# A two-layer transformer block on eight cores: the last down tile of the table decode packed, and a new order of steps

**Profile.** How to read it: one execution, slowest core, us unless ns; L and a number is a source line. 1 busy time by engine, 2 the same in 40 slices (tenths; PEclk the granted TensorE clock), 3 DMA queues, 4 the chain that set the end, 5 groups by cost and what they waited for, 6 DMA issues and landing times.

```text
span 214.7 us, 4496 instructions; the slowest of 8 cores (211.8 to 214.7 us)
## 1 busy us (share of the span) xinstructions
PE 185.2 (86%) x1670; PEld 160.8 (75%) x1670; DVE 156.9 (73%) x285; ACT 128.7 (60%) x222; POOL 95.8 (45%) x98
## 2 busy tenths in 40 slices
PE   2282598789999979998999898799998999999993
PEld 1272576585598957897998787798887998889893
DVE  2889999999489998746599866886285765544662
ACT  4699878696799657982626723275562544562420
POOL 6520050400421316867766784684873073625320
PEclk9998579997699999999999999999999999999999
DMA  6890456004651301299600575301660403300011
GB/s 129 172 355 22 83 97 104 15 6 68 105 98 27 102 2 50 62 320 297 258 0 10 90 180 108 112 0 30 150 108 16 76 12 108 109 0 3 0 49 49
DMA packets 10744, 19.22 MB, mean 89 GB/s; under 512 B 2372, under 2 KB 4068, under 8 KB 10724
## 3 DMA queue, kind: packets, MB, share of 16 engines
q1 hardware_dynamic: 10724, 18.94, 36.1%
HBM read 12.04 MB, written 0.54 MB: 59 GB/s over the span
## 4 chain that ended last, share of the span: by engine, by line
PE 47%; DVE 20%; issue 6%; SPq 5%; DMA 3%; ACT 1%; DVEq 0%
DVE mx L960 6%; PE gu L566 5%; DVE values L861 5%; PE gu L568 5%; PE gu L567 5%; SPq L485 4%; PE pv L667 4%; PE acc L566 3%; PE acc L567 3%; PE acc L568 3%; DMA stk<-split 3%; PE paira L641 2%; PE pairb L641 2%; DVE th L1002 2%; PE pv L670 2%
## 5 line engine op out<-in xcount | busy, mean ns | idle before, releaser
L861 DVE COPY_PREDICATED values<-bits,values 128x1024 f32<-128x1024 uint16 (+1 forms) x28 | 39.0, 1421 | 0.7
L566 PE MATMUL gu<-xT,wG 128*128 128x256 f32 x112 | 32.9, 294 | 0.4 <-DVE hb L1009 0.4
L568 PE MATMUL gu<-xT,wG 128*128 128x256 f32 x112 | 31.6, 282 | 0.0
L567 PE MATMUL gu<-xT,wG 128*128 128x256 f32 x112 | 31.6, 282 | 0.0
L1045 POOL TENSOR_TENSOR hs<-hb,hs 128x256 fp32r<-128x256 f32 (+1 forms) x18 | 16.5, 918 | 31.3 <-ACT hs L837 31.3
L828 ACT ACTIVATE th<-gu 128x256 f32<-128x256 f32 (+1 forms) x40 | 15.3, 383 | 20.4 <-PE gu L568 20.3
L1073 POOL TENSOR_TENSOR hb<-hb,combB 128x256 f32<-128x256 f32 x22 | 16.5, 755 | 22.9 <-DVE hb L1009 19.0
L837 ACT CAST hs<-hb 128x256 fp32r<-128x256 f32 (+1 forms) x40 | 16.0, 408 | 17.8 <-POOL hb L1073 12.3
L1002 DVE SCALAR_TENSOR_TENSOR th<-th,gu 128x256 f32<-128x256 f32 (+1 forms) x40 | 16.5, 413 | 10.8 <-ACT th L828 10.8
L566 PEld LDWEIGHTS gu<-xT,wG 128*128 128x128 f32 x112 | 21.1, 188 | 1.5 <-DVE hb L1009 1.0
L1032 POOL TENSOR_TENSOR wA<-values,wA 128x1024 fp32r<-128x1024 f32 (+1 forms) x3 | 7.4, 2455 | 32.3 <-ACT wA L770 31.4
(11 more groups left out here) (199 smaller groups left out, 546.8 us busy)
## 6 DMA issues: line engine op xcount, KB each, us to landing
stk<-split SPq DMA_DIRECT2D x96, 64.0 KB, 2.3
rawG<-w_lin SPq DMA_DIRECT2D x7, 512.0 KB, 9.2
rawA<-w_lin SPq DMA_DIRECT2D x8, 256.0 KB, 4.3
combB<-comb_kept SPq DMA_DIRECT2D x4, 512.0 KB, 4.1
rawQ<-w_lin SPq DMA_DIRECT2D x1, 776.0 KB, 10.5
idx<-idx SPq DMA_DIRECT2D x3, 256.0 KB, 8.8
...
```

Of the source, the lines that this page charges most:

```text
L566: pe.matmul(out, lhs(0), rhs(0), start=start, stop=False, **more)
L567: pe.matmul(out, lhs(0), rhs(1), start=False, stop=False, **more)
L568: return pe.matmul(out, lhs(1), rhs(0), start=False, stop=stop, **more)
L861: dve.copy_predicated(value_of(r, kept), bit_of(r, bit), value_of(r, other)).then_inc(select_done, 1)
```

**Timings so far.**

| | before |
|---|---|
| median of 3 runs | 217.16 us (216.42 to 228.0) |
| the profiled execution's own time | 216.43 us |
| its span, slowest core | 214.7 us (cores 211.8 to 214.7) |
| busy: PE, DVE, ACT, POOL | 185.2, 156.9, 128.7, 95.8 us |
| chain that ended last, by engine | PE 47%, DVE 20%, issue 6%, SP's queue 5%, DMA 3%, ACT 1% |

**Reference program.**

```python
def _ghost_linear(x, idx, lut):
    w = lut[idx]                       # 16 values; gate/up idx 688 x 256, down idx 256 x 688
    return jnp.einsum('bsh,oh->bso', x, w)
h = silu(_ghost_linear(x, gate_idx, lut)) * _ghost_linear(x, up_idx, lut)
y = _ghost_linear(h, down_idx, lut)
x = x + attention0(layernorm(x)) + y                      # layer 0: 16 heads of 16, causal
x = x + attention1(xn) + top2_of_8_experts(xn) + shared(xn)   # layer 1, xn = layernorm(x), rotary q and k
```

**Modification.** The short last down tile holds 48 rows of 256 columns and had 256 columns of the last chunk. It now lies in 128 columns: rows 0 to 47 hold its first 128 columns, rows 64 to 111 its second 128. The last chunk is 1120 columns wide. After the decode a transfer (MOVE) copies the second half to rows 0 to 47 beside the first, and the last down tile's product (D:r:5) waits for it. The lists of all five engines are new.

```diff
 CHUNKS = ((("A", 0, GU_HALF),), (("C", 0, 4 * D),), (("A", GU_HALF, GU_HALF),),
-          (("A", 2 * GU_HALF, N_GU0 - 2 * GU_HALF), ("C", 4 * D, 2 * D)))
+          (("A", 2 * GU_HALF, N_GU0 - 2 * GU_HALF), ("C", 4 * D, D + P)))
...
 ORDERS, "sp":
-        IDX:0 LUT XL:0 XL:1 LOAD:qk0 IDX:1 MASKS LOAD:qkv1 LOAD:v0 IDX:2 LOAD:wo0 IDX:3 STK:0:0 STK:0:1 STK:0:2 STK:0:3
-        NM:0:0 NM:0:1 STK:1:0 STK:1:1 STK:1:2 STK:1:3 LOAD:dn1_1 LOAD:dn1_0 NM:1:0 NM:1:1 LOAD:dn1_3
...
+        IDX:0 LUT XL:0 XL:1 MASKS LOAD:qk0 IDX:1 IDX:3 ROPE LOAD:v0 LOAD:qkv1 IDX:2 STK:0:0 STK:0:1 STK:0:2 STK:0:3
+        NM:0:0 NM:0:1 STK:1:0 STK:1:1 STK:1:2 STK:1:3 NM:1:0 LOAD:wo0 LOAD:dn1_2 LOAD:dn1_0 LOAD:dn1_1 NM:1:1 LOAD:wo1
+        MOVE:0:0 LOAD:dn1_3 LOAD:gu1_0 LOAD:gu1_1 LOAD:gu1_5 LOAD:gu1_6 LOAD:gu1_3 LOAD:gu1_2 LOAD:gu1_4 LOAD:dn1_6
...
 ORDERS, "pe":
-        WARM:5 X:0 WARM:0 WARM:11 WARM:3 QK:0 X:1 V:0 WARM:4 MAX:0:0 MAX:0:1 MXM:0:0 MXM:0:1 WARM:10 MAX:0:2 MXM:0:2
-        WARM:2 MAX:0:3 MXM:0:3 G:0:0 WARM:13 MAX:0:4 MAX:0:5 MXM:0:4 WARM:7 MXM:0:5 WARM:6 MAX:0:6 MXM:0:6 MAX:0:7
-        MXM:0:7 NM:0:0 NM:0:1 QK:1 ST:0:0 STM:0:0 G:0:1 ...
+        WARM:5 X:0 WARM:10 WARM:11 QK:0 WARM:7 WARM:0 X:1 WARM:2 V:0 MAX:0:0 MAX:0:1 MXM:0:0 MXM:0:1 G:0:0 G:0:1 MAX:0:2
+        MAX:0:3 MXM:0:2 MXM:0:3 WARM:3 MAX:0:4 MXM:0:4 WARM:4 NM:0:0 MAX:0:5 MXM:0:5 MAX:0:6 MXM:0:6 MAX:0:7 MXM:0:7
+        QK:1 NM:0:1 WARM:13 WARM:6 ST:0:0 STM:0:0 ...
 ORDERS, "dve":
-        BIT:0:0 DIFF BIT:0:1 BIT:0:2 LNS:0 BIT:0:3 LNS:1 LNN:0 SELECT:0:0 SELECT:0:1 LO:qk0 X:0 BIT:1:0 SELECT:0:2
-        SELECT:0:3 SELECT:0:4 SELECT:0:5 QK:0 SELECT:0:6 LO:v0 BIT:1:1 LNN:1 SELECT:1:0 SELECT:1:1 X:1 ...
+        BIT:0:0 DIFF BIT:0:1 BIT:0:2 BIT:0:3 LNS:0 LNS:1 SELECT:0:0 LNN:0 SELECT:0:1 LO:qk0 X:0 LNN:1 BIT:1:0 SELECT:0:2
+        SELECT:0:3 SELECT:0:4 QK:0 SELECT:0:5 LO:v0 SELECT:0:6 X:1 ...
...
-        idx = sb("idx", [P, N_GU0 + N_DN0], U16)
+        idx = sb("idx", [P, N_GU0 + N_DN0 - P], U16)
...
+                elif kind == "MOVE":
+
+                    chunk_ready(sp, N_CHUNKS - 1)
+                    at = (T0 - 1) * D
+                    whole = wC[:, :, :].bitcast(F32)
+                    sp.dma_start(whole[0:T0_LAST, :, at + P:at + D], whole[UP_AT:LAST_WIDE, :, at:at + P]).then_inc(short_moved, 16)
...
                     if r < B:
                         chunk_ready(pe, CHUNK_OF_D[j])
+                        if j == T0 - 1:
+                            pe.wait_ge(short_moved, 16)
...
+    short = idx_dn[0:T0_LAST, (T0 - 1) * D:].copy()
+    idx_dn = np.ascontiguousarray(idx_dn[:, 0:T0 * D - P])
+    idx_dn[:, (T0 - 1) * D:] = 0
+    idx_dn[0:T0_LAST, (T0 - 1) * D:], idx_dn[UP_AT:LAST_WIDE, (T0 - 1) * D:] = short[:, 0:P], short[:, P:]
```

More of the change, by code:

```diff
@@ L110 @@
     "sp": """
-        IDX:0 LUT XL:0 XL:1 LOAD:qk0 IDX:1 MASKS LOAD:qkv1 LOAD:v0 IDX:2 LOAD:wo0 IDX:3 STK:0:0 STK:0:1 STK:0:2 STK:0:3
-        NM:0:0 NM:0:1 STK:1:0 STK:1:1 STK:1:2 STK:1:3 LOAD:dn1_1 LOAD:dn1_0 NM:1:0 NM:1:1 LOAD:dn1_3
-        LOAD:gu1_0 LOAD:gu1_2 LOAD:gu1_5 LOAD:gu1_1 LOAD:wo1 LOAD:dn1_2 ROPE LOAD:gu1_6 LOAD:gu1_3 LOAD:gu1_4
-        LOAD:dn1_5 LOAD:dn1_4 STK:2:0 KEEP:2 STK:2:1 SPREAD:2:0 STK:2:2 STK:2:3 NM:2:0 SPREAD:2:1 NM:2:1 STK:3:0
-        SPREAD:2:2 LOAD:dn1_6 STK:3:1 STK:3:2 NM:3:0 STK:3:3 KEEP:3 SPREAD:3:0 NM:3:1 SPREAD:3:1 SPREAD:3:2 OUT:2
@@ L116 @@
-        OUT:3
+        IDX:0 LUT XL:0 XL:1 MASKS LOAD:qk0 IDX:1 IDX:3 ROPE LOAD:v0 LOAD:qkv1 IDX:2 STK:0:0 STK:0:1 STK:0:2 STK:0:3
+        NM:0:0 NM:0:1 STK:1:0 STK:1:1 STK:1:2 STK:1:3 NM:1:0 LOAD:wo0 LOAD:dn1_2 LOAD:dn1_0 LOAD:dn1_1 NM:1:1 LOAD:wo1
+        MOVE:0:0 LOAD:dn1_3 LOAD:gu1_0 LOAD:gu1_1 LOAD:gu1_5 LOAD:gu1_6 LOAD:gu1_3 LOAD:gu1_2 LOAD:gu1_4 LOAD:dn1_6
+        LOAD:dn1_5 LOAD:dn1_4 STK:2:0 KEEP:2 STK:2:1 SPREAD:2:0 STK:2:2 STK:2:3 SPREAD:2:1 NM:2:0 SPREAD:2:2 NM:2:1
+        STK:3:0 STK:3:1 STK:3:2 STK:3:3 NM:3:0 KEEP:3 SPREAD:3:0 SPREAD:3:1 SPREAD:3:2 NM:3:1 OUT:2 OUT:3
@@ L117 @@
     """,
     "pe": """
-        WARM:5 X:0 WARM:0 WARM:11 WARM:3 QK:0 X:1 V:0 WARM:4 MAX:0:0 MAX:0:1 MXM:0:0 MXM:0:1 WARM:10 MAX:0:2 MXM:0:2
-        WARM:2 MAX:0:3 MXM:0:3 G:0:0 WARM:13 MAX:0:4 MAX:0:5 MXM:0:4 WARM:7 MXM:0:5 WARM:6 MAX:0:6 MXM:0:6 MAX:0:7
-        MXM:0:7 NM:0:0 NM:0:1 QK:1 ST:0:0 STM:0:0 G:0:1 ST:0:1 STM:0:1 ST:0:2 STM:0:2 ST:0:3 STM:0:3 PV:0:0 ST:0:4
-        STM:0:4 ST:0:5 STM:0:5 PV:0:1 ST:0:6 ST:0:7 STM:0:6 STM:0:7 PV:0:2 MAX:1:0 MXM:1:0 MAX:1:1 MXM:1:1 G:0:2
-        MAX:1:2 MAX:1:3 MXM:1:2 MXM:1:3 G:0:3 G:1:0 NM:1:0 PV:0:3 MAX:1:4 MAX:1:5 MXM:1:4 MXM:1:5 D:0:0 D:0:1 G:1:1
@@ L124 @@
[L124 to L133, removed]
@@ L134 @@
-        ST:3:7 PV:3:2 G:3:8 G:3:9 D:3:5 D:3:6 D:3:7 G:3:10 G:3:11 OT:2 PV:3:3 D:3:8 G:3:12 D:3:9 TR:3 PROJ:2 OT:3
-        G:3:13 D:3:10 PROJ:3 D:3:11 D:3:12 D:3:13
+        WARM:5 X:0 WARM:10 WARM:11 QK:0 WARM:7 WARM:0 X:1 WARM:2 V:0 MAX:0:0 MAX:0:1 MXM:0:0 MXM:0:1 G:0:0 G:0:1 MAX:0:2
+        MAX:0:3 MXM:0:2 MXM:0:3 WARM:3 MAX:0:4 MXM:0:4 WARM:4 NM:0:0 MAX:0:5 MXM:0:5 MAX:0:6 MXM:0:6 MAX:0:7 MXM:0:7
+        QK:1 NM:0:1 WARM:13 WARM:6 ST:0:0 STM:0:0 ST:0:1 STM:0:1 ST:0:2 STM:0:2 ST:0:3 STM:0:3 PV:0:0 ST:0:4 ST:0:5
@@ new lines @@
+        STM:0:4 STM:0:5 PV:0:1 ST:0:6 ST:0:7 STM:0:6 STM:0:7 PV:0:2 MAX:1:0 MXM:1:0 MAX:1:1 PV:0:3 MXM:1:1 G:0:2 MAX:1:2
+        MAX:1:3 MXM:1:2 MXM:1:3 G:0:3 V:1 NM:1:0 D:0:0 D:0:1 MAX:1:4 MAX:1:5 MXM:1:4 MXM:1:5 G:1:0 G:1:1 MAX:1:6 MAX:1:7
+        MXM:1:6 MXM:1:7 G:1:2 ST:1:0 STM:1:0 D:0:2 NM:1:1 D:0:3 ST:1:1 ST:1:2 STM:1:1 STM:1:2 D:1:0 ST:1:3 STM:1:3 TR:0
+        PV:1:0 ST:1:4 STM:1:4 G:1:3 ST:1:5 ST:1:6 PV:1:1 STM:1:5 D:1:1 STM:1:6 ST:1:7 PV:1:2 STM:1:7 OT:0 G:0:4 G:0:5
+        D:1:2 D:1:3 PROJ:0 D:0:4 D:0:5 PV:1:3 TR:1 G:1:4 OT:1 G:1:5 X:2 PROJ:1 QK:2 G:2:0 G:2:1 D:1:4 D:1:5 G:2:2 WARM:8
@@ new lines @@
+        VR:2 G:2:3 D:2:0 CT:2 D:2:1 X:3 G:2:4 G:2:5 MAX:2:0 MAX:2:1 MXM:2:0 MXM:2:1 G:2:6 MAX:2:2 MXM:2:2 MAX:2:3 D:2:2
+        MXM:2:3 QK:3 NM:2:0 D:2:3 D:2:4 G:2:7 D:2:5 G:2:8 ST:2:0 MAX:2:4 MXM:2:4 D:2:6 ST:2:1 G:2:9 ST:2:2 MAX:2:5
+        MXM:2:5 G:2:10 MAX:2:6 MAX:2:7 MXM:2:6 MXM:2:7 D:2:7 D:2:8 ST:2:3 PV:2:0 NM:2:1 G:2:11 G:2:12 PV:2:1 ST:2:4
+        ST:2:5 G:2:13 ST:2:6 ST:2:7 PV:2:2 D:2:9 MAX:3:0 MAX:3:1 MXM:3:0 D:2:10 MXM:3:1 D:2:11 PV:2:3 MAX:3:2 MAX:3:3
+        MXM:3:2 MXM:3:3 G:3:0 VR:3 NM:3:0 G:3:1 MAX:3:4 MAX:3:5 MXM:3:4 MXM:3:5 G:3:2 G:3:3 D:2:12 CT:3 D:2:13 ST:3:0
@@ L136 @@
+        MAX:3:6 MXM:3:6 G:3:4 ST:3:1 MAX:3:7 MXM:3:7 G:3:5 ST:3:2 ST:3:3 D:3:0 D:3:1 TR:2 NM:3:1 D:3:2 G:3:6 G:3:7
+        PV:3:0 ST:3:4 ST:3:5 PV:3:1 D:3:3 D:3:4 D:3:5 D:3:6 ST:3:6 ST:3:7 PV:3:2 OT:2 G:3:8 G:3:9 G:3:10 D:3:7 PV:3:3
+        D:3:8 TR:3 PROJ:2 G:3:11 OT:3 G:3:12 G:3:13 PROJ:3 D:3:9 D:3:10 D:3:11 D:3:12 D:3:13
     """,
     "act": """
-        VALUE:0:0 VALUE:0:1 VALUE:0:2 VALUE:0:3 HI:qk0 VALUE:0:4 X:0 VALUE:0:5 VALUE:0:6 VALUE:0:7 HI:v0 QK:0
-        VALUE:1:0 VALUE:1:1 VALUE:1:2 VALUE:1:3 VALUE:1:4 X:1 VALUE:1:5 V:0 WHI:0 VALUE:1:6 VALUE:1:7 VALUE:2:0
@@ L140 @@
[L140 to L149, removed]
@@ L150 @@
-        H:3:2 G:3:4 NM:3:1 ST:3:2 ST:3:3 H:3:3 G:3:5 PV:3:0 H:3:4 ST:3:4 ST:3:5 G:3:6 G:3:7 H:3:5 PV:3:1 H:3:6
-        ST:3:6 H:3:7 PV:3:2 G:3:8 ST:3:7 G:3:9 H:3:8 G:3:10 OT:2 H:3:9 H:3:10 G:3:11 PV:3:3 G:3:12 H:3:11 OT:3
-        H:3:12 G:3:13 H:3:13
+        VALUE:0:0 VALUE:0:1 VALUE:0:2 VALUE:0:3 HI:qk0 X:0 VALUE:0:4 VALUE:0:5 VALUE:0:6 VALUE:0:7 QK:0 VALUE:1:0
+        VALUE:1:1 HI:v0 VALUE:1:2 X:1 VALUE:1:3 WHI:0 VALUE:1:4 V:0 VALUE:1:5 VALUE:1:6 VALUE:1:7 VALUE:2:0 NM:0:0 G:0:0
+        G:0:1 VALUE:2:1 VALUE:2:2 VALUE:2:3 VALUE:2:4 VALUE:2:5 NM:0:1 QK:1 VALUE:2:6 VALUE:2:7 ST:0:0 ST:0:1 ST:0:2
@@ new lines @@
+        ST:0:3 WHI:1 PV:0:0 ST:0:4 ST:0:5 PV:0:1 WHI:2 ST:0:6 ST:0:7 PV:0:2 VALUE:3:0 VALUE:3:1 VALUE:3:2 VALUE:3:3
+        G:0:2 H:0:0 H:0:1 VALUE:3:4 G:0:3 NM:1:0 V:1 VALUE:3:5 H:0:2 H:0:3 HI:qkv1 G:1:0 PV:0:3 HI:wo0 VALUE:3:6
+        VALUE:3:7 G:1:1 ST:1:0 NM:1:1 H:1:0 H:1:1 ST:1:1 ST:1:2 ST:1:3 HI:dn1_0 PV:1:0 G:1:2 ST:1:4 WHI:3 G:1:3 PV:1:1
+        ST:1:5 ST:1:6 H:1:2 ST:1:7 OT:0 H:1:3 G:0:4 G:0:5 PV:1:2 HI:wo1 H:0:4 H:0:5 HI:gu1_0 PV:1:3 HI:gu1_1 HI:dn1_2
+        OT:1 G:1:4 G:1:5 X:2 H:1:4 H:1:5 HI:dn1_1 HI:gu1_3 HI:gu1_2 G:2:0 HI:gu1_6 G:2:1 H:2:0 H:2:1 ROTHI:2 VR:2 LT:2
@@ new lines @@
+        G:2:2 HI:gu1_4 CT:2 G:2:3 X:3 HI:dn1_3 H:2:2 HI:gu1_5 G:2:4 G:2:5 HI:dn1_4 H:2:3 H:2:4 H:2:5 G:2:6 NM:2:0 H:2:6
+        G:2:7 G:2:8 ST:2:0 ST:2:1 HI:dn1_6 H:2:7 H:2:8 ST:2:2 G:2:9 G:2:10 HI:dn1_5 ROTHI:3 NM:2:1 PV:2:0 ST:2:3 G:2:11
+        H:2:9 ST:2:4 ST:2:5 G:2:12 PV:2:1 ST:2:6 ST:2:7 H:2:10 H:2:11 G:2:13 PV:2:2 PV:2:3 H:2:12 H:2:13 VR:3 NM:3:0
+        G:3:0 G:3:1 H:3:0 LT:3 G:3:2 CT:3 H:3:1 G:3:3 ST:3:0 H:3:2 ST:3:1 G:3:4 ST:3:2 ST:3:3 H:3:3 H:3:4 NM:3:1 G:3:5
+        G:3:6 G:3:7 PV:3:0 H:3:5 ST:3:4 H:3:6 PV:3:1 ST:3:5 ST:3:6 ST:3:7 PV:3:2 OT:2 G:3:8 H:3:7 G:3:9 H:3:8 H:3:9
@@ L153 @@
+        G:3:10 PV:3:3 G:3:11 H:3:10 OT:3 G:3:12 H:3:11 G:3:13 H:3:12 H:3:13
     """,
     "dve": """
```

(27 more changed lines are left out.)

**Effect.** The kernel now needs 5.7% more time.

The changed kernel takes 228.89 us (median of 4 runs, 227.83 to 229.19) against 216.79 us: 1.057 times as long, 95% interval 1.051 to 1.064. Every core of it is slower, 221.3 to 226.1 us in the profiled execution.

A forecast was written before the change was run, and what follows sets the result against it. VectorE was taken to set the pace until about 85 us, with PE nearly always busy behind it. From 217.2 us, 0.9 for the packing and 0.6 for the clock were subtracted, giving 215.7 us, between 212.3 and 218.8.

The forecast's parts named there:

- The packed tile: Last chunk's selects and bit steps on VectorE, 128 of 1248 columns fewer: 1.4 us off VectorE, 0.9 us at the end.
- The transfer of the packed half is hidden behind PE's work: After the decode: one added transfer of 48 partitions, hidden because its product stands behind several microseconds of PE work.
- The new order moves more than the packing removes, but mostly permutes: Lists of steps: the second norm and its transposes come forward, zero products fill PE's gap; 0.6 us gain on average counted.
- zero products ahead of 24 us: PE's gap ahead of 24 us, clock 0.50 while VectorE was busy 5.00 of 5 us: little can come of it.
- a better clock at 50 to 60: 50 to 60 us, clock 0.66 with PE busy 10.00 of 10: at full clock up to 3 us less, not certain.
- The other side: PE waiting at a few steps or another low-clock stretch on PE-bound work: 3 us or more, 220 us; slower by over 2% 0.11.

**Why the prediction was wrong.**

The forecast was 215.7 us, a little faster; measured were 228.89 us against 216.79, 12.1 us slower (ratio 1.057, interval 1.051 to 1.064).

**The main cause.** The new lists make VectorE's steps on SBUF meet GpSimd's long subtractions on SBUF (the low parts of weights), and the two engines then work one after the other. In the changed kernel two norm instructions took 4.87 us instead of 0.74, two 8-column selections 3.44 instead of 0.36, a select 3.2 instead of 1.3, a bit step 2.38 instead of 0.44. VectorE's busy time rose by 11.7 us with the same 285 instructions; these four meetings add up to 11.1. Four waits that hold GpSimd's subtractions back, with nothing else changed, ended three of the meetings and shortened the fourth (the bit step took 1.36 us). They took the kernel from 12.1 to 4.5 us above the kernel before on the same chip: 225 to 226 us with the first wait, 223.7 with two (ratio 1.030), 221.1 with four (1.021). The other way round, the norm's root moved ahead of two subtractions in GpSimd's list of the kernel before made that kernel 4.4 us slower (221.38, ratio 1.023, interval 1.018 to 1.027).

**The packed tile (right in mechanism, too high in its size and its worth).** The prediction said that a tenth fewer columns takes 0.18 us off each of seven selects and 1.4 us off VectorE, bit steps included, of which 0.9 reach the end. With the packing alone and the old order a select fell from 1720 to 1594 ns, 0.13 us each and 0.9 us for seven, a bit step from 476 to 445, and the time stayed (217.72 for 217.29 us, ratio 0.999, interval 0.995 to 1.003). By its one trace PE had gained half a microsecond after the decode, and then a ScalarE step waited 1.64 us for a transfer of layer 1's weights, with round 1's last exponential behind it in the list; that this ate the gain was not tested.

**The transfer of the packed half is hidden behind PE's work (right).** With the packing alone the kernel does not get slower. The transfer was issued at 85.1 us and landed 2.0 us later, and the product that needs it starts at 93.5 us.

**"The new order moves more than the packing removes, but mostly permutes" (wrong: this is the step that failed).** It was priced at 0.6 us of gain and cost 12. No row told which steps of VectorE and GpSimd run side by side, and the prediction did not ask which would now do so. The trace of the kernel before held hints: a subtraction of 1024 columns took 2.35 us beside maxima, 3.24 us when it began during a select, and round 3's two norm instructions took 1.70 us beside GpSimd where round 2's took 0.74. From its timeline:

```profile
29.02 1.33 DVE L861 COPY_PREDICATED values<-bits,values 128x1024 f32<-128x1024 uint16 x1
120.49 1.70 DVE L919 TENSOR_SCALAR xn<-xt,mv,rstd 128x256 f32<-128x256 f32 x2
...
29.28 3.24 POOL L1032 TENSOR_TENSOR wA<-values,wA 128x1024 fp32r<-128x1024 f32 x1 [17.04 <-ACT wA L770]
39.37 2.35 POOL L1032 TENSOR_TENSOR wC<-values,wC 128x1024 fp32r<-128x1024 f32 x1 [6.84 <-ACT wC L770]
```

**Little to gain from zero products ahead of 24 us, up to 3 us from a better clock at 50 to 60 (the first not isolated; in the second the clock rose and no time was won).** The granted clock was full from 20 to 25 us where it had been 0.50, but it was 0.75 and 0.57 in the next two stretches of 5 us. From 50 to 60 us the slowest core had 0.83 instead of 0.66, but PE was busy 8.52 instead of 10.00 us and VectorE 9.67 instead of 6.84: VectorE set the pace there.

**The other side was named with the wrong mechanism.** It said 220 us by new waits or a stretch more of low clock. The clock came into it as a follower: PE waited 3.4 us for the stretched norm, and then its granted clock was 0.60 of full from 105 to 110 us, that is mostly the lower level of 1.2 GHz, where it had been 1.00 (2.4 GHz) before. The price of that alone was not isolated.

**What stays open.** With four waits the kernel is still 4.5 us above the kernel before, ratio 1.021, and the interval of 1.017 to 1.026 leaves open on which side of 2% it lies. Of this, 3.1 us are there when round 1's attention ends (101.8 us for 98.7, one execution of each), so that much of what the first 60 us lost (about 4 us) is not explained. With two waits, putting the first gate tiles of PE and ScalarE elsewhere did not help (ratios 1.029 and 1.037 against 1.030). Other stretched pairs were seen and not tried: the subtraction of chunk 0, 4.72 us for 3.24 before, for which PE's first gate tile waited 1.9 us, and VectorE's 22 splits of hidden rows in layer 1, 13.1 us for 9.7 before and still 12.4 with four waits. The rest may be the order of PE itself.
